# Sparse graph layers on one core: the candidates' presence as a sign on ScalarE, finds ahead of the count, edge products after the weighted sums

## The chip, the cores and the metric

The kernel runs on one core of one Trainium2 chip. The metric is the time of one execution on the device in microseconds; the median of three runs is compared. One further execution was profiled, and all rows of the trace come from it.

## What is computed

Two graph layers with a layer norm after each, on 4096 nodes of 128 features. The adjacency matrix `adj` is 4096 by 4096, sparse (about five entries in a row, the diagonal always among them), and its nonzero values are positive distances. Cut to what matters here:

```python
msg = x @ W + B
sens = exp(-(1/adj - 1)**2 / (2 * 0.5 * 0.5))
weights = where(adj < 1.0, sens, 0.0)
x = layernorm(x + weights @ msg)          # first layer
# second layer: three graph attention heads over adj and two GRU cells
x = layernorm(x + L1(x, adj, adj, ...))
```

A zero of `adj` weighs nothing, so the first layer is a sum over the few nonzeros of each row.

## The kernel before

**Stages.** A short stage makes the messages `msg` and stores them in HBM. The first stage (`extract`, about 30 to 450 us) reads `adj` once, 128 rows (one tile, 2 MB) at a time in 32 steps, finds the nonzeros of each row, packs them into a list of edges, and computes the first layer. The second stage (`logits`, `attention`) works from the edge lists and isn't touched by the change.

**The work on one tile** passes through the engines over several steps; step `t` of an engine serves tile `t` in its front part and older tiles in its later parts. All orders are written out by hand, one program for each engine, and semaphores tie them.

- VectorE (DVE), tile `t`: per quarter of a row the eight largest values (`max`, L535, L546, L547, L556), which of these 32 candidates are there (`there`, L560), their running count (`posf`, L565), their positions (four times `find`, L529), then from the products in `psB` the tile's base and middle (`pay` columns BASE and MID, L583), the rank of each candidate (L591), and the mask of edge slots `Q` (L596). For tile `t-1`: the packing of the edge list out of `psE` (`eo`, `kv`, a reduction) to the indices `idx` (L578). For tile `t-2`: the weights `wt` (L543).
- TensorE (PE): `hand_over(t-1)` packs the edges into `psE`; `turn(t, g)` transposes the sign matrix quarter by quarter; `place_edges(t)` (L808, L809) multiplies the count by two constant matrices into `psB`; `total(t-2)` (L828, L829, L832) adds x, the diagonal and the weighted messages of tile `t-2`. Its order in a step is hand over, turn 0, 1, 2, place, total, turn 3.
- ScalarE (ACT): `sign` of each quarter (L672), `keep` of each transposed quarter (L679), the distance `Q` from the middle (L754, it waits for L583), the exponential of the weights (L686, L689), and the layer norm of older tiles. `keep(t-1, 3)` stands after `sign(t, 0)`.
- GpSimd (POOL): `windows(t-2)` builds the selection matrices `S` (L466); `gather(t-1)` issues five indirect DMAs (L487) that fetch 128 message rows each by `idx`; `clear` zeroes the diagonal block of the tile two steps on, between the first and the second of them.
- SP: `load_rows(t)` issues the load of tile `t` into the buffer of tile `t-2` once VectorE has ended the finds of tile `t-2` (L311) and then loads the messages `mt` of tile `t-2` (L423) in the same queue.

`total(t)` waits for the selection matrices, the diagonal, all five gathers, `mt`, and the normalised tile `t-2`:

```python
pe.wait_ge(s_prod, t + 1)
pe.wait_ge(s_dg, t + 1)
pe.wait_ge(s_gath[b], 16 * CHUNKS * (h + 1))
pe.wait_ge(s_x[b], 16 * (h + 1))
```

Of the kernel before, what the change touches and what calls it, by code (L numbers as in the profile page):

```python
# [21 lines left out]
ALU = mybir.AluOpType  # L22
ACT = mybir.ActivationFunctionType
# [7 lines left out]
CAND = 8 * SEG  # L31
# [299 lines left out]
def extract(nc, ctx, sb, ps, sem, m, bufs, d, table_d, padded_d, msg_d):  # L331
# [49 lines left out]
    s_gath = [sem(f"s_gath{b}", ctx) for b in range(2)]  # L381
    names = ("s_off", "s_wt", "s_mid", "s_dist", "s_scan", "s_sign", "s_turn", "s_mask", "s_cnt", "s_base", "s_pay",
             "s_edge", "s_idx", "s_q", "s_sq", "s_exp", "s_prod", "s_sum", "s_dg", "s_kept", "s_neg", "s_var", "s_rs",
             "s_shift", "s_h", "s_ht", "s_htc", "s_v", "s_chain")
    (s_off, s_wt, s_mid, s_dist, s_scan, s_sign, s_turn, s_mask, s_cnt, s_base, s_pay,
     s_edge, s_idx, s_q, s_sq, s_exp, s_prod, s_sum, s_dg, s_kept, s_neg, s_var, s_rs,
     s_shift, s_h, s_ht, s_htc, s_v, s_ch) = (sem(n + "1", ctx) for n in names)
    names = ("s_zero", "s_none", "s_wl", "s_wt1", "s_wt2", "s_wc", "s_bl", "s_bias", "s_bc", "s_bt", "s_bad", "s_cntd")
    (s_zero, s_none, s_wl, s_wt1, s_wt2, s_wc, s_bl, s_bias, s_bc, s_bt, s_bad, s_cntd) = (
        sem(n + "w", ctx) for n in names)  # L390
# [121 lines left out]
    def _(dve):  # L512
        ch = Chain(dve, s_ch)

        def step(t, b, h):


            a = 1 - b
            scanned, packed, weighed = not over(t, NT), has(t, 1), has(t, 2)
            ch.restart()  # L520
            top, key, rank = (pay[:, b, at:at + CAND] for at in (VAL, KEY, RANK))
            ed = psE[:, a, 0:CHUNKS * SENT].rearrange("p (c y) -> p c y", y=SENT)
            if packed:
                record = m["rec_all"][:, t - 1, :]
                groups = m["rec_all"][:, t - 1, 0:REC * CHUNKS].rearrange("p (g c) -> p g c", c=CHUNKS)
            shape = [P, CHUNKS, KEPT]
            seg = lambda g: m["A"][:, b * N + g * SEGW:b * N + (g + 1) * SEGW]
            best = lambda g: pay[:, b, VAL + 8 * g:VAL + 8 * g + 8]
            find = lambda g: dve.max_index(pos[:, 8 * g:8 * g + 8], best(g), seg(g))  # L529
            if scanned:  # L530
                dve.wait_ge(s_off, t + 1)
                if not early(t, 2):
                    dve.wait_ge(s_kept, t - 1)
                dve.sem_inc(s_gv, 1)
                dve.max(best(0), seg(0))  # L535
            if weighed:
                dve.wait_ge(s_exp, t - 1)
                if not early(t, 4):
                    dve.wait_ge(s_prod, t - 3)
                    dve.wait_ge(s_dg, t - 3)  # L540
                dve.sem_inc(s_gv, 1)

                dve.scalar_tensor_tensor(wt[:, b, :], z[:, b, :], 1.0, e[:, b, :], ALU.is_lt, ALU.mult)\  # L543
                    .then_inc(s_wt, 1)
            if scanned:
                dve.max(best(1), seg(1))  # L546
                dve.max(best(2), seg(2))  # L547
            if packed:

                dve.wait_ge(s_edge, t)  # L550
                dve.sem_inc(s_gv, 1)
                ch.mark(dve.tensor_tensor(eo[:, :, :], ed[:, :, ERANK:ERANK + KEPT], spread(m["edge1"][:, :], 2, shape),
                                          ALU.is_equal))
                dve.tensor_copy(groups[:, RROW:RBASE + 1, :].rearrange("p g c -> p c g"), ed[:, :, EOWN:EOWN + 2])
            if scanned:
                ch.mark(dve.max(best(3), seg(3)))  # L556
            if scanned or packed:
                ch.wait()
            if scanned:
                ch.link(dve.tensor_scalar(there[:, :], top, 0.0, None, ALU.is_gt))  # L560
            if packed:
                ch.mark(dve.tensor_tensor(kv[:, :, :, :], ed[:, :, EKEY:EKEY + 2 * KEPT].rearrange(
                    "p c (g q) -> p c g q", g=2), spread(eo[:, :, :], 2, [P, CHUNKS, 2, KEPT]), ALU.mult))
            if scanned:
                dve.tensor_tensor_scan(posf[:, :], there[:, :], zero[:, :], 0.0, ALU.add, ALU.add).then_inc(s_cnt, 1)  # L565
                find(0)
            ch.wait()
            if packed:
                ch.mark(dve.tensor_reduce(groups[:, RKEY:RVAL + 1:RVAL, :].rearrange("p g c -> p c g"),
                                          kv[:, :, :, :], AX, ALU.add))  # L570
            if scanned:
                find(1)
            if packed:
                ch.wait()
                if not early(t, 3):
                    dve.wait_ge(s_sum, t - 2)
                    dve.sem_inc(s_gv, 1)
                dve.tensor_scalar(idx[:, a, :], groups[:, RKEY, :], -1.0, 0.0, ALU.add, ALU.max).then_inc(s_idx, 1)  # L578
                ch.mark(dve.tensor_scalar(z[:, a, :], record[:, RVAL * CHUNKS:RECS], TINY, None, ALU.max))
            if scanned:  # L580
                dve.wait_ge(s_base, t + 1)
                dve.sem_inc(s_gv, 1)
                dve.tensor_tensor(pay[:, b, BASE:MID + 1], psB[:, 0:2], m["shifted"][:, :], ALU.add).then_inc(s_mid, 1)  # L583
                find(2)
            if packed:
                ch.wait()
                dve.reciprocal(q[:, a, :], z[:, a, :]).then_inc(s_q, 1)
            if scanned:
                dve.wait_ge(s_mid, t + 1)
                dve.sem_inc(s_gv, 1)  # L590
                dve.scalar_tensor_tensor(rank, posf[:, :], pay[:, b, BASE:BASE + 1], there[:, :], ALU.add, ALU.mult)  # L591
                ch.link(find(3))
                dve.sem_inc(s_scan, 1)
                dve.wait_ge(s_dist, t + 1)
                dve.sem_inc(s_gv, 1)
                dve.tensor_scalar(Q[:, :], Q[:, :], posf[:, CAND - 1:CAND], None, ALU.is_lt)  # L596
                dve.tensor_tensor(key, pos[:, :], m["segoff"][:, :], ALU.add).then_inc(s_pay, 1)  # L597
# [62 lines left out]
    def _(act):  # L660
# [5 lines left out]
        def sign(t, b, g):  # L666
            if g == 0:
                act.wait_ge(s_off, t + 1)
            if not (early(t, 1) and g < 2):
                act.wait_ge(s_turn, SEG * t + g - 1)  # L670
            act.sem_inc(s_ga, 1)
            act.activation(sg[:, g % 2, :], m["A"][:, b * N + g * SEGW:b * N + (g + 1) * SEGW], ACT.Sign,  # L672
                           accum_out=m["signs"][:, t, g:g + 1]).then_inc(s_sign, 1)

        def keep(t, g):

            act.wait_ge(s_turn, SEG * t + g + 1)
            act.sem_inc(s_ga, 1)
            act.activation(m["maskT"][:, 8 * g:8 * g + 8, bass.ds(t * P, P)],  # L679
                           psT[:, g % 2, :].rearrange("p (j i) -> p j i", i=P), ACT.Copy,  # L680
                           scale=float(FP8_ONE)).then_inc(s_mask, 1)
# [45 lines left out]
        def step(t, b, h):  # L727
            scanned = not over(t, NT)
            if scanned:
                sign(t, b, 0)  # L730
                if not early(t, 1):
                    keep(t - 1, 3)
            elif not over(t, NT + 1):
                keep(t - 1, 3)
            if has(t, 4):
                normalise(t - 4, b, h - 2)
            if has(t, 2):
                diagonal(t - 2, b)
            if scanned:
                sign(t, b, 1)  # L740
                keep(t, 0)
            if has(t, 3):
                spread_of(t - 3, 1 - b)
            if scanned:
                sign(t, b, 2)
                keep(t, 1)
            if has(t, 5):
                keep_h(t - 5)
            if scanned:
                sign(t, b, 3)  # L750
                keep(t, 2)
                act.wait_ge(s_mid, t + 1)
                act.sem_inc(s_ga, 1)
                act.activation(Q[:, :], m["iota"][:, :], ACT.Abs, bias=pay[:, b, MID:MID + 1],  # L754
                               scale=2.0).then_inc(s_dist, 1)
            if has(t, 1):
                expo(t - 1, 1 - b)
# [4 lines left out]
    def _(pe):  # L762
# [81 lines left out]
        def step(t, b, h):  # L844
            if has(t, 1):
                hand_over(t - 1, 1 - b)
            if has(t, 6):
                values(t - 6)
            if has(t, 5):
                turn_h(t - 5, 1 - b)  # L850
            if t < NT:
                turn(t, 0)
                turn(t, 1)
                turn(t, 2)
                place_edges(t)
            if has(t, 2):
                total(t - 2, b, h - 1)
            if t < NT:
                turn(t, 3)

        for t in range(NT + 6):
# [1516 lines left out]
```

## Time and profile before

| | |
|---|---|
| median of 3 runs | 811.25 us (807.49 to 811.47) |
| the profiled execution | 812.06 us, its span 810.3 us |
| TensorE busy | 68% of the span |
| VectorE busy | 79% |
| ScalarE busy | 63% |
| GpSimd busy | 62% |
| mean granted TensorE clock | 0.780 of full speed |

A share of busy time is a mean over stages. In the first stage VectorE is busy nearly all the time; in the second it isn't. The times of the rows below are microseconds from the start of the span. A timeline row gives the start, the duration, the engine, the line, the operation with what it writes and reads, the count, and in brackets how long the engine had been idle and what ended that. A row of the windows view gives the stretch, its length, the busy time and count of TensorE, its weight loads, VectorE, ScalarE and GpSimd, then the granted TensorE clock as a share of full speed, the mean busy share of the 16 DMA engines, and the GB/s moved. A row of the tile view gives the shortest, median and longest duration in ns, then the first and the last start in us.

### The profile page before, as it was taken

How to read it: one execution, taken by the hardware profiler on the slowest of the kernel's cores; microseconds unless marked ns; L12 is line 12 of the kernel's file. 1: busy time of each engine (PE TensorE's matmuls, PEld its weight loads, DVE VectorE, ACT ScalarE, POOL GpSimd, SP SyncE). 2: the span in 40 equal slices, each digit the busy share in tenths (PEclk: the TensorE clock that was granted, in tenths of full speed). 3: DMA queues.
4: the chain of work that ended last, by engine and by line, in shares of the span. 5: the costliest groups of instructions: out<-in, count | busy, mean ns of one | idle time of the engine just before them, and what ended most of it. 6: DMA issues, size and time to landing. Idle time of an engine off the chain costs nothing. (4 is left out here: it accounts for less than half of the span.)

```text
span 810.3 us, 13419 instructions
## 1 busy us (share of the span) xinstructions
PE 553.8 (68%) x3703; PEld 425.0 (52%) x3703; DVE 640.2 (79%) x1693; ACT 507.7 (63%) x1116; POOL 501.6 (62%) x710
## 2 busy tenths in 40 slices
PE   4557566675766666665765554178999898898882
PEld 4546455574665555555654422155655565555562
DVE  2699999999999999999997040365888878888664
ACT  2487878888788887878876100144655555565634
POOL 2047787877778787787878401777777777850000
PEclk9755776857757676777767567578999999999987
DMA  7854665756566575665653141222222222210001
GB/s 246 217 200 154 224 203 182 242 155 234 178 204 213 173 239 165 225 197 187 222 163 88 28 108 9 53 51 51 54 50 47 48 62 49 60 34 14 13 14 39
DMA packets 52325, 103.22 MB, mean 127 GB/s; under 512 B 15891, under 2 KB 43046, under 8 KB 48166
## 3 DMA queue, kind: packets, MB, share of 16 engines
q1 hardware_dynamic: 42022, 81.12, 29.7%
q0 software_dynamic: 10240, 21.32, 13.0%
q8 instruction: 32, 0.52, 0.3%
q14 instruction: 31, 0.25, 0.1%
HBM read 96.05 MB, written 6.36 MB: 126 GB/s over the span
## 5 line engine op out<-in xcount | busy, mean ns | idle before, releaser
L487 POOL DMA_INDIRECT G<-messages,idx x160 | 161.7, 1011 | 90.8 <-DVE idx L578 55.8
L1561 POOL DMA_INDIRECT maskT<-node_table,idx_all x160 | 166.6, 1041 | 80.3 <-issue 79.4
L802 PE MATMUL psT<-identb,sg 128*128 128x128 bf16 x1024 | 97.6, 253 | 85.3 <-ACT sg L672 84.5
L529 DVE FIND_INDEX8 pos<-pay,A 128x8 uint32<-128x1024 f32 x128 | 155.3, 1213 | 0.0
L679 ACT ACTIVATE maskT<-psT 128x1024 bf16 (+1 forms) x128 | 130.5, 1020 | 31.5 <-PE psT L802 29.0
L672 ACT ACTIVATE sg<-A 128x1024 bf16<-128x1024 f32 x128 | 134.8, 1053 | 12.7 <-POOL A L449 6.7
L802 PEld LDWEIGHTS psT<-identb,sg 128*128 128x128 bf16 x1024 | 76.8, 115 | 106.9 <-ACT sg L672 97.6
L1961 PE MATMUL psS<-maskT 128*128 128x256 f32 x384 | 102.9, 423 | 20.7 <-DVE maskT L1669 20.7
L466 POOL TENSOR_SCALAR S<-iota,rec_all,wt 128x64 f32<-128x64 f32 x192 | 109.1, 578 | 0.1
L1961 PEld LDWEIGHTS psS<-maskT 128*128 128x128 f32 x384 | 78.4, 211 | 35.0 <-DVE maskT L1669 23.5
L828 PE MATMUL psY<-eye,yT 128*128 128x129 f32 x64 | 24.4, 483 | 62.6 <-issue 46.9
L832 PE MATMUL psY<-G,S 128*64 128x129 f32 x384 | 65.4, 431 | 0.0
L815 PE MATMUL psE<-pay,Q 128*128 128x91 f32 x320 | 55.8, 337 | 10.4 <-DVE pay L597 10.0
L815 PEld LDWEIGHTS psE<-pay,Q 128*128 128x128 f32 x320 | 52.3, 251 | 12.4 <-DVE pay L597 12.1
L1568 POOL TENSOR_TENSOR maskT<-maskT,power 128x4 f32<-128x4 f32 (+1 forms) x9 | 9.3, 1036 | 76.2 <-DVE maskT L1741 76.1
L832 PEld LDWEIGHTS psY<-G,S 128*64 128x64 f32 x384 | 52.6, 222 | 7.2 <-issue 7.0
L828 PEld LDWEIGHTS psY<-eye,yT 128*128 128x128 f32 x64 | 15.8, 308 | 64.7 <-issue 52.6
L1846 ACT ACTIVATE maskT<-maskT,rec_all 128x64 f32<-128x64 f32 x192 | 48.9, 334 | 0.0
L1908 ACT ACTIVATE maskT<-maskT 128x48 f32<-128x48 f32 x32 | 7.8, 243 | 63.7 <-DVE maskT L1615 63.7
L1669 DVE TENSOR_TENSOR maskT<-maskT 128x576 f32<-128x576 f32 x64 | 45.4, 750 | 0.2
L535 DVE MAX8 pay<-A 128x8 f32<-128x1024 f32 x32 | 39.2, 1224 | 6.9 <-POOL A L449 3.6
L1949 PEld LDWEIGHTS psL<-maskT 128*64 128x64 f32 x384 | 19.8, 145 | 47.0 <-DVE maskT L1594 27.4
(210 smaller groups left out, 1225.5 us busy)
## 6 DMA issues: line engine op xcount, KB each, us to landing
A<-in_adj SPq DMA_DIRECT2D x32, 2048.0 KB
G<-messages,idx POOLq DMA_INDIRECT x160
maskT<-node_table,idx_all POOLq DMA_INDIRECT x160, 2.8
messages<-A SPq DMA_DIRECT2D x8, 258.0 KB, 5.0
mt<-messages SPq DMA_DIRECT2D x32, 64.5 KB, 9.3
A<-in_x SPq DMA_DIRECT2D x4, 512.0 KB, 6.5
node_table<-hrow SPq DMA_DIRECT2D x32, 64.0 KB, 7.6
A<-node_table SPq DMA_DIRECT2D x1, 2048.0 KB, 10.9
```

The source lines that it names most:

```text
L466: last = pool.tensor_scalar(S[:, b, v, :], m["iota"][:, side * HALF:(side + 1) * HALF], m["rec_all"][:, t, RROW * CHUNKS + c:RROW * CHUNKS ...
L487: pool.indirect_dma_start(G[:, b, c, :], None, msg_d[:, :], bass.IndirectOffsetOnAxis(ap=idx[:, b, c:c + 1], axis=0))\
L529: find = lambda g: dve.max_index(pos[:, 8 * g:8 * g + 8], best(g), seg(g))
L672: act.activation(sg[:, g % 2, :], m["A"][:, b * N + g * SEGW:b * N + (g + 1) * SEGW], ACT.Sign, accum_out=m["signs"][:, t, g:g + 1]).then_ ...
L679: act.activation(m["maskT"][:, 8 * g:8 * g + 8, bass.ds(t * P, P)], psT[:, g % 2, :].rearrange("p (j i) -> p j i", i=P), ACT.Copy, scale=f ...
L802: last = pe.transpose(psT[:, g % 2, j * P:(j + 1) * P], sg[:, g % 2, j * P:(j + 1) * P], m["identb"][:, :])
L815: last = pe.matmul(psE[:, b, c * SENT:(c + 1) * SENT].rearrange("p (g y) -> p g y", y=7), Q[:, c * P:(c + 1) * P], pay[:, b, :].rearrange( ...
L832: last = pe.matmul(psY[side * HALF:(side + 1) * HALF, b, 0:SUM], S[:, b, v, :], G[:, b, v - side, :], start=False, stop=(v % 3 == 2))
L1561: pool.indirect_dma_start(G[:, t % GB, c, :], None, padded_d[:, :], bass.IndirectOffsetOnAxis(ap=e["idx"][:, t, c:c + 1], axis=0))\
L1669: last = dve.tensor_tensor(S[:, b, first:first + SIDE, HALF:K4 * HALF].rearrange("p v (k i) -> p v k i", i=HALF), spread(R[:, t % 4, first ...
L1846: last = act.activation(S[:, t % 2, v, 0:HALF], R[:, t % 4, v, :], ACT.Copy, scale=value(t, chunk_of(v)))
L1961: last = pe.matmul(psS[:, side * wide:(side + 1) * wide], G[:, t % GB, chunk_of(v), 0:P], S[:, t % 2, v, :], start=(v % SIDE == 0), stop=( ...
```

## The change

1. Presence of the candidates leaves VectorE. `there` was a comparison with zero (a `tensor_scalar`, L560, with a wait ahead and a wait behind it). It is now an activation `Sign` on ScalarE, which stands after `sign(t, 3)` and ahead of `keep(t, 2)` and waits for a new semaphore `s_top` of the last `max`. VectorE waits for it through a new semaphore `s_there`.
2. VectorE's order: the running count (the scan that makes `posf`) moves from ahead of the first find to behind the second; the third find moves ahead of the wait for `psB`; the fourth find moves ahead of the rank.
3. TensorE's order: `place_edges(t)` moves from ahead of `total(t-2)` to behind it.

```diff
             if scanned:
-                ch.mark(dve.max(best(3), seg(3)))
-            if scanned or packed:
+                dve.max(best(3), seg(3)).then_inc(s_top, 1)
+            if packed:
                 ch.wait()
-            if scanned:
-                ch.link(dve.tensor_scalar(there[:, :], top, 0.0, None, ALU.is_gt))
-            if packed:
                 ch.mark(dve.tensor_tensor(kv[:, :, :, :], ed[:, :, EKEY:EKEY + 2 * KEPT].rearrange(
                     "p c (g q) -> p c g q", g=2), spread(eo[:, :, :], 2, [P, CHUNKS, 2, KEPT]), ALU.mult))
             if scanned:
-                dve.tensor_tensor_scan(posf[:, :], there[:, :], zero[:, :], 0.0, ALU.add, ALU.add).then_inc(s_cnt, 1)
+                dve.wait_ge(s_top, t + 1)
+                dve.sem_inc(s_gv, 1)
                 find(0)
-            ch.wait()
             if packed:
+                ch.wait()
                 ch.mark(dve.tensor_reduce(groups[:, RKEY:RVAL + 1:RVAL, :].rearrange("p g c -> p c g"),
                                           kv[:, :, :, :], AX, ALU.add))
             if scanned:
                 find(1)
+                dve.wait_ge(s_there, t + 1)
+                dve.sem_inc(s_gv, 1)
+                dve.tensor_tensor_scan(posf[:, :], there[:, :], zero[:, :], 0.0, ALU.add, ALU.add).then_inc(s_cnt, 1)
...
             if scanned:
+                find(2)
                 dve.wait_ge(s_base, t + 1)
                 dve.sem_inc(s_gv, 1)
                 dve.tensor_tensor(pay[:, b, BASE:MID + 1], psB[:, 0:2], m["shifted"][:, :], ALU.add).then_inc(s_mid, 1)
-                find(2)
             if packed:
                 ch.wait()
                 dve.reciprocal(q[:, a, :], z[:, a, :]).then_inc(s_q, 1)
             if scanned:
+                ch.mark(find(3))
                 dve.wait_ge(s_mid, t + 1)
                 dve.sem_inc(s_gv, 1)
                 dve.scalar_tensor_tensor(rank, posf[:, :], pay[:, b, BASE:BASE + 1], there[:, :], ALU.add, ALU.mult)
-                ch.link(find(3))
+                ch.wait()
                 dve.sem_inc(s_scan, 1)
...
                 sign(t, b, 3)
+                act.wait_ge(s_top, t + 1)
+                act.sem_inc(s_ga, 1)
+                act.activation(there[:, :], pay[:, b, VAL:VAL + CAND], ACT.Sign).then_inc(s_there, 1)
                 keep(t, 2)
...
                 turn(t, 2)
-                place_edges(t)
             if has(t, 2):
                 total(t - 2, b, h - 1)
             if t < NT:
+                place_edges(t)
                 turn(t, 3)
```

## Rows read from the trace of the kernel before

**Rows 1.** Windows view: four steps of the first stage.

```profile
211.00:262.00 51.00, 35.75 (x260) 31.35 (x260) 49.14 (x105) 43.22 (x87) 39.81 (x65) 0.67 0.60 200
```

**Rows 2.** Timeline of VectorE, step 15.

```profile
218.75 0.55 DVE L596 TENSOR_SCALAR Q<-Q,posf 128x640 f32<-128x640 f32 x1 [0.26 <-DVE pos L529]
...
223.09 1.22 DVE L556 MAX8 pay<-A 128x8 f32<-128x1024 f32 x1
224.34 0.40 DVE L560 TENSOR_SCALAR there<-pay 128x32 f32<-128x32 f32 x1
224.78 0.45 DVE L562 TENSOR_TENSOR kv<-psE,eo 128x280 f32<-128x280 f32 x1
225.14 0.47 DVE L565 TENSOR_TENSOR_SCAN posf<-there,zero 128x32 f32<-128x32 f32 x1
225.53 0.06 DVE L529 MATCH_VALUE_LOAD pos<-pay,A 128x8 f32 x1
...
228.26 0.15 DVE L578 TENSOR_SCALAR idx<-rec_all 128x5 uint32 x1
...
228.39 0.15 DVE L583 TENSOR_TENSOR pay<-psB,shifted 128x2 f32<-128x2 f32 x1
...
229.96 1.21 DVE L529 FIND_INDEX8 pos<-pay,A 128x8 uint32<-128x1024 f32 x1
```

**Rows 3.** Tile view of `there`, VectorE, all 32 steps.

```profile
L560 DVE TENSOR_SCALAR there<-pay x32: 181/400/622, 30.8 to 429.6; 128x32 f32<-128x32 f32 x32
L565 DVE TENSOR_TENSOR_SCAN posf<-there,zero x32: 215/467/567, 31.0 to 430.4; 128x32 f32<-128x32 f32 x32
```

**Rows 4.** Timeline of GpSimd, steps 14 and 15.

```profile
216.02 1.11 POOL L487 DMA_INDIRECT G<-messages,idx  x1 [1.76 <-DVE idx L578]
...
217.75 0.99 POOL L487 DMA_INDIRECT G<-messages,idx  x1 [0.16 <-issue]
219.05 1.07 POOL L487 DMA_INDIRECT G<-messages,idx  x1 [0.30 <-issue]
...
221.68 0.95 POOL L487 DMA_INDIRECT G<-messages,idx  x1 [0.30 <-issue]
...
222.98 3.44 POOL L466 TENSOR_SCALAR S<-iota,rec_all,wt 128x64 f32<-128x64 f32 x6
...
228.70 1.11 POOL L487 DMA_INDIRECT G<-messages,idx  x1 [1.38 <-DVE idx L578]
```

**Rows 5.** Timeline of the SP queue, end of step 14.

```profile
218.95 0.43 SPq L311 DMA_DIRECT2D A<-in_adj  x1
219.43 0.44 SPq L423 DMA_DIRECT2D mt<-messages  x1
```

**Rows 6.** Windows view of one microsecond each, columns as in rows 1.

```profile
227.00:228.00 1.00, 0.10 (x1) 0.02 (x1) 1.00 (x3) 1.00 (x3) 0.26 (x1) 0.50 0.28 83
228.00:229.00 1.00, 0.53 (x2) 0.56 (x3) 1.00 (x6) 0.63 (x2) 0.30 (x1) 0.50 0.00 0
```

**Rows 7.** Timeline of TensorE, step 15.

```profile
226.15 0.53 PE L808 MATMUL psB<-posf,before 128*128 128x1 f32 x2
226.54 0.56 PE L809 MATMUL psB<-posf,center 128*128 128x1 f32 x2
228.47 0.77 PE L828 MATMUL psY<-eye,yT 128*128 128x129 f32 x2 [1.36 <-issue]
...
231.57 1.03 PE L802 MATMUL psT<-identb,sg 128*128 128x128 bf16 x8
```

**Rows 8.** Tile view of `mt`: time from issue to landing, all steps.

```profile
DMA to landing us min/median/max: 1.9/9.3/10.3
```

**Rows 9.** Timeline of ScalarE, step 15.

```profile
219.65 1.02 ACT L679 ACTIVATE maskT<-psT 128x1024 bf16 x1 [0.48 <-PE psT L802]
...
226.23 1.06 ACT L672 ACTIVATE sg<-A 128x1024 bf16<-128x1024 f32 x1
...
228.66 0.83 ACT L754 ACTIVATE Q<-iota,pay 128x640 f32<-128x640 f32 x1 [0.37 <-DVE pay L583]
```

More of the change, by code:

```diff
@@ L383, in extract @@
              "s_edge", "s_idx", "s_q", "s_sq", "s_exp", "s_prod", "s_sum", "s_dg", "s_kept", "s_neg", "s_var", "s_rs",
-             "s_shift", "s_h", "s_ht", "s_htc", "s_v", "s_chain")
+             "s_shift", "s_h", "s_ht", "s_htc", "s_v", "s_chain", "s_top", "s_there")
     (s_off, s_wt, s_mid, s_dist, s_scan, s_sign, s_turn, s_mask, s_cnt, s_base, s_pay,
      s_edge, s_idx, s_q, s_sq, s_exp, s_prod, s_sum, s_dg, s_kept, s_neg, s_var, s_rs,
-     s_shift, s_h, s_ht, s_htc, s_v, s_ch) = (sem(n + "1", ctx) for n in names)
+     s_shift, s_h, s_ht, s_htc, s_v, s_ch, s_top, s_there) = (sem(n + "1", ctx) for n in names)
     names = ("s_zero", "s_none", "s_wl", "s_wt1", "s_wt2", "s_wc", "s_bl", "s_bias", "s_bc", "s_bt", "s_bad", "s_cntd")
```

## The prediction, made before the change was run

> **What bounds the kernel now.** I read the page first, for the stages, then the windows view. In four steps of the first stage VectorE is busy 49.14 of 51.00 us [rows 1]; the other engines have several us to spare. A step takes (429.6 - 30.8) / 31 = 12.86 us by the first and last start of `there` [rows 3]. Next came the timelines of one step on every engine. On VectorE one operation follows the other; the only gap is 0.26 us ahead of `Q` [rows 2]. So VectorE's chain sets the step, and an edit that shortens it could pay 32 times.
>
> Then I asked what else is almost as long, because the change also reorders TensorE. I write E for the end of a step's last find: 218.75 - 0.26 = 218.49 for step 14 [rows 2]. In step 15 the placing products run at E + 7.7 and end at 227.10, E + 8.6, and the weighted sums start only at 228.47, E + 10.0, after 1.36 us of idle time that the profile calls issue [rows 7]. What releases them? The selection matrices were done at 222.98 + 3.44 = 226.42 [rows 4]. The last gather was issued by 222.63 [rows 4], but it is a transfer, and at 218.95, while the gathers were being issued, the 2 MB load of the next tile went out [rows 5]. The DMA engines are busy until some way into the stretch 227 to 228 (share 0.28) and idle in 228 to 229 (0.00) [rows 6]. `mt`, issued right behind the tile's load, lands 9.3 us later in the median [rows 8]: 219.43 + 9.3 = 228.7. This `mt` is for the next tile's sums, so it isn't the input waited for; it marks when the load ahead of it is through. My reading: the gathers issued after the load (the third at 219.05 to the fifth [rows 4]) lie in the DMA engines behind it, and the weighted sums start when they land, about 10.0 to 10.2 us after E. Today this costs nothing: nobody on VectorE waits for the weighted sums in that step, and the products for `psB` are ahead of them.
>
> **The presence and the finds.** Removed from VectorE: `there`. From max 3 to `there` is 1.25 us, to `kv` another 0.44, and `kv` to scan 0.36 [rows 2]. Behind a max of 1.22 an operation that doesn't wait would start after about 1.14 (operations overlap by 0.08, as the scan of 0.47 and the value load 0.39 after its start), so the removal saves 0.44 + 0.11 = 0.55 in this step; with `there` between 0.18 and 0.62 [rows 3] it is 0.3 to 0.75. The rank moves into the 0.26 of idle time behind the last find and costs nothing there, which saves its 0.13 ahead of it (from `pay` to the start of find 3 are 1.57, of which find 2 with its load takes 1.2 and the reciprocal and a load 0.24); were that cover gone, it would cost the 0.13 again. The scan is only moved; it takes 0.39 of the chain here and between 0.22 and 0.57 by itself [rows 3], and at its new place GpSimd's windows (until 226.42 [rows 4]) are over. The two new waits and increments: no row prices a semaphore increment alone; between 0 and the 0.11 of the wait ahead of `there`; I take 0, as the same pair ahead of L583 leaves only 0.13 from `idx` through two instructions [rows 2].
>
> For the spread of `there` the Trainium skill, SBUF — State Buffer, section "SBUF: two separate sides", says that VectorE and GpSimd share a pair of ports as an exclusive lock. By it the scan at its new place would stay near 0.22, by the median row it would take 0.47: 0.25 us, which the wait below swallows either way.
>
> So VectorE alone would need: E to max 3 4.60, to `kv` 1.14, to find 0 0.36, find 0, reduction and find 1 together 2.73 (225.53 to 228.26), scan 0.2 to 0.4, `idx` and `z` 0.13, find 2 1.20, then `pay` (0.07), reciprocal and value load (0.16) and find 3 (1.21): 11.9 us, or 12.05 with the 0.27 of the loop's branch in every second step. Against 12.86 the edit offers 0.8 us a step, 24 us in all, if nobody else is late.
>
> **`there` on ScalarE.** The activation stands behind `sign(t, 3)`, which starts 6.58 us after `keep(t-1, 3)` and takes 1.06 [rows 9]. An activation on 32 columns isn't in the rows; between 0.17 and 0.45, and I take 0.2 plus 0.2 for the semaphore. So `there` is ready 8.0 us after that keep. The keep itself stands behind `Q`, the exponential and `sign(t, 0)`: after `pay` I count 0.27 to `Q` (228.39 to 228.66 [rows 2, 9]), 0.8 for it, 0.8 for the exponential, 1.1 for the sign: 3.0 after `pay`, so E + 1.5. Then `there` is ready at E + 9.5, where find 1 ends at E + 8.85: the scan waits about 0.6 and `idx` comes at E + 9.8, as now (228.26, E + 9.8 [rows 2]). Alone this would eat most of the gain.
>
> **The placing products behind the weighted sums.** This is the term that decides. `pay` needs `psB`, and behind `pay` on VectorE stand the reciprocal, find 3, rank, `Q`, and the end of the step; on SP the next tile's load waits for that end, on ScalarE `Q` and the next signs. Now `psB` comes after:
> - weighted sums start at E + 10.0, their inputs as argued behind the tile's load. Fewer gathers will lie behind it (below), which may give 0.2;
> - the sums take 231.57 - 228.47 = 3.10 [rows 7];
> - the placing products take 0.39 + 0.56 = 0.95 at granted clock 0.50 (1.2 GHz), the level the clock has there [rows 6, 7];
> - semaphore to `pay` 0.1; `pay` to the end of find 3 1.44.
>
> Sum 10.0 + 3.10 + 0.95 + 0.1 + 1.44 = 15.6 us a step in place of 12.86, plus 2.7. `psB` is ready at E + 14.1, where VectorE arrives at about E + 11.1 with the late scan: a wait of 3 us in every step.
>
> **Does the gather stay behind the load?** With a step of 15.6 us the gathers have more time before the next load. The first is issued 0.44 after `idx` (228.26 to 228.70 [rows 2, 4]), so at E + 10.25; the fifth starts 5.66 later and takes 0.95 [rows 4]: E + 15.9 to 16.9, which is 0.3 to 1.3 after the next E. The load goes out 0.46 after E [rows 2, 5]. Today the second gather starts 1.20 before the load and the third 0.10 after it. The fifth would start 0.15 before it and end 0.8 after: nearer to the third, so I count it behind the load. One gather behind it holds the sums like three. But it is close. If it lands ahead of the load, that step's sums start right after turn 2, at 226.15 - 219.65 = 6.5 after the keep [rows 7, 9], E + 8.0, and the step takes 8.0 + 5.6 = 13.6. After so short a step three gathers are late again and the next step is long.
>
> Only steps 2 to 30 have both sums and a load that can hold them: 29. With nearly all long and one in ten short: 0.9 x 2.7 + 0.1 x 0.7 = 2.5, rounded up to 2.6 for the branch, times 29 = 75 us. Against the profiled execution: 812.06 + 75 = 887; the median lies 0.8 below that execution, so 887 minus 1, and with rounding I say 886.
>
> **Rivals.**
> - Long and short steps take turns, or mix half and half: (15.6 + 13.6) / 2 = 14.6, plus 1.7, times 29 = 50: 861. For it: the margin of the fifth gather is tenths of a us. Chance 0.25.
> - The gathers aren't held by the load: every step is 13.6, plus 0.7, times 29 = 20: 831. Against it: the sums start after the DMA engines fall idle [rows 6, 7]. The Trainium skill, DMA: Bandwidth & Descriptors, section "Queues, rings and completion order", says that a DMA engine takes turns between its queues packet by packet, by which a gather issued during the load would slip in early. By that rule the time is this rival's; here the last gather was issued by 222.63 and the sums waited until 228.47. Chance 0.08.
> - Faster, VectorE sets the step alone: 24 us less, 787. It needs `psB` at E + 10.6, so the sums by E + 10.6 - 0.1 - 0.95 - 3.1 = E + 6.45, so `keep(t-1, 3)` at about E. For it: VectorE has no slack today and all its edits shorten it. Against it: the sums start at E + 10.0, and the keep at 219.65 is E + 1.2 [rows 9]. From E + 7.2 on it is no gain. Chance 0.05.
> - No change: the saved 0.8 meets a wait of the same size. Sums at E + 7.3. Chance 0.03.
>
> **How the numbers follow.** Forecast 0.59: 886, own range 871 to 901 (one step in three short: plus 2.07, times 29 = 60, 871; all 29 long with the sums at E + 10.4: plus 3.1, 90, 901). Half and half 0.25: 861, and with the sums 0.45 earlier in each step 848. The three other cases hold 0.16 and are left out: the range is 848 to 901. About 0.5% (4 us) is what a measurement of this kernel tells from no change. Slower 0.59 + 0.25 + 0.08 = 0.92; same 0.03; faster 0.05.
>
> **What would show it.** In the profile after: `there` gone from VectorE; VectorE's busy share in the first stage down to about 12 of 15.6; a new idle time ahead of L583's line of about 3 us a step, ended by TensorE's placing products; the weighted sums at E + 10 and the products right behind them; `idx` at E + 9.8; the tile's load 15 us apart. ScalarE waits for `pay` ahead of `Q` for 3 us too. The second stage is unchanged. The prediction is wrong if the sums start earlier than E + 8.5 in most steps (the gathers then weren't behind the load), or if `psB` is ready before find 2 ends.

## The result: 865 us, slower by 6.8%

| | before | changed |
|---|---|---|
| median | 810.81 us (807.49 to 811.47, 4 runs) | 865.17 us (862.95 to 866.67, 4 runs) |
| span of the profiled execution | 810.3 us | 863.1 us |
| VectorE busy in the whole span | 79% | 73% |
| mean granted TensorE clock | 0.780 | 0.710 |

The ratio is 1.0677, 95% interval 1.0639 to 1.0715. The forecast was 886 us, the range 848 to 901: right side, inside the range, 21 us too high.

**Where the time went.** The same window as [rows 1], in the changed kernel:

```profile
211.00:262.00 51.00, 35.69 (x225) 31.46 (x226) 40.95 (x86) 36.67 (x75) 35.47 (x58) 0.57 0.53 170
```

VectorE is busy 40.95 of 51 us where it was 49.14. It no longer sets the step; it waits. The waits in the first stage (window 50 to 470 us; total us, times, the longest):

```profile
POOL G L487 <- DVE idx L579: 90.0, 29, 8.9
ACT Q L759 <- DVE pay L585: 81.9, 29, 5.1
...
DVE pay L585 <- PE psB L814: 45.2, 28, 3.9
...
DVE posf L573 <- ACT there L755: 26.3, 27, 1.2
```

Two waits on VectorE are new: 45.2 us for the placing products and 26.3 us for the presence. I write E for the end of a step's last find, as in the prediction. From the ends of the finds, steps 2 to 30 took 12.81 us on average before and 14.71 now; 1.90 times 29 is 55 us, and the span grew by 52.8. The lower mean clock of TensorE is not the cause: the sums took 3.05 us where they had 3.10 [rows 7].

One step in full, step 13, E = 213.48. VectorE (compare [rows 2]):

```profile
212.26 1.22 DVE L529 FIND_INDEX8 pos<-pay,A 128x8 uint32<-128x1024 f32 x1
...
218.05 1.22 DVE L556 MAX8 pay<-A 128x8 f32<-128x1024 f32 x1
219.18 0.43 DVE L559 TENSOR_TENSOR kv<-psE,eo 128x280 f32<-128x280 f32 x1
...
221.14 1.22 DVE L529 FIND_INDEX8 pos<-pay,A 128x8 uint32<-128x1024 f32 x1
223.60 0.23 DVE L573 TENSOR_TENSOR_SCAN posf<-there,zero 128x32 f32<-128x32 f32 x1 [1.24 <-ACT there L755]
223.78 0.17 DVE L579 TENSOR_SCALAR idx<-rec_all 128x5 uint32 x1
...
226.91 0.16 DVE L585 TENSOR_TENSOR pay<-psB,shifted 128x2 f32<-128x2 f32 x1 [1.56 <-PE psB L814]
...
227.12 1.22 DVE L529 FIND_INDEX8 pos<-pay,A 128x8 uint32<-128x1024 f32 x1
```

TensorE in the same step (compare [rows 7]): the sums start at E + 9.2, the products follow them, and `pay` follows 0.15 us after the products' end at 226.76.

```profile
221.27 0.62 PE L807 MATMUL psT<-identb,sg 128*128 128x128 bf16 x8 [2.35 <-ACT sg L674]
222.64 0.77 PE L833 MATMUL psY<-eye,yT 128*128 128x129 f32 x2 [0.74 <-issue]
...
225.74 0.59 PE L813 MATMUL psB<-posf,before 128*128 128x1 f32 x2
226.19 0.57 PE L814 MATMUL psB<-posf,center 128*128 128x1 f32 x2
```

Turn 2 was through at 221.89, so TensorE stood ready for 0.74 us. The gathers that the sums wait for (GpSimd, compare [rows 4]), then the tile's load between them (SP, compare [rows 5]), then the windows view around the start of the sums (compare [rows 6]):

```profile
212.48 0.95 POOL L487 DMA_INDIRECT G<-messages,idx  x1 [0.30 <-issue]
213.74 0.95 POOL L487 DMA_INDIRECT G<-messages,idx  x1 [0.30 <-issue]
214.99 0.94 POOL L487 DMA_INDIRECT G<-messages,idx  x1 [0.30 <-issue]
```

```profile
213.94 0.43 SPq L311 DMA_DIRECT2D A<-in_adj  x1
```

```profile
221.00:222.00 1.00, 0.62 (x8) 0.45 (x8) 1.00 (x3) 1.00 (x3) 0.20 (x1) 0.96 0.53 168
222.00:223.00 1.00, 0.36 (x2) 0.39 (x3) 0.36 (x1) 1.00 (x3) 0.00 (x0) 0.50 0.06 16
```

Again the sums start when the DMA engines have fallen idle. The trace's records of single DMA transfers say which gathers were held. The gather issued at 212.48 moved its first data at 214.14. The one issued at 213.74, 0.20 us ahead of the load, did so only at 218.50, and the one issued at 214.99 at 220.14; the load's own data moved from 215.00 to 222.07. The last of the five landed at 222.06, and the sums started 0.58 us later. In every step from 2 to 30 of the kernel before they started 0.76 to 1.27 us after the last gather landed, in the changed kernel 0.49 to 0.86 in all but steps 3, 5 and 30.

There is a step in the same trace where no gather is behind the load: in step 3 (E = 68.33) the fifth gather was issued at 67.49, 1.29 ahead of the load, and the sums started at E + 8.0, right behind turn 2. That step took 12.86 us. The fifth gather, the load, the sums:

```profile
67.49 0.94 POOL L487 DMA_INDIRECT G<-messages,idx  x1 [0.30 <-issue]
```

```profile
68.78 0.43 SPq L311 DMA_DIRECT2D A<-in_adj  x1
```

```profile
76.30 0.74 PE L833 MATMUL psY<-eye,yT 128*128 128x129 f32 x2
```

### The profile page after: what moved, and what is told of

Its sections match the earlier page's. It is cut to its first block and busy times, and to the rows that moved or that the text cites. A ratio compares the mean times of both kernels' runs of the same rounds, so it can differ in the third digit from the quotient of the medians.

```text
span 863.1 us, 13515 instructions
## 1 busy us (share of the span) xinstructions
PE 603.2 (70%) x3703; PEld 470.1 (54%) x3703; DVE 627.2 (73%) x1661; ACT 507.8 (59%) x1148; POOL 497.0 (58%) x710
## 5 line engine op out<-in xcount | busy, mean ns | idle before, releaser
L487 POOL DMA_INDIRECT G<-messages,idx x160 | 159.5, 997 | 130.2 <-DVE idx L579 95.2
L1566 POOL DMA_INDIRECT maskT<-node_table,idx_all x160 | 164.6, 1029 | 80.2 <-issue 79.4
L807 PE MATMUL psT<-identb,sg 128*128 128x128 bf16 x1024 | 115.9, 293 | 71.2 <-ACT sg L674 70.4
L807 PEld LDWEIGHTS psT<-identb,sg 128*128 128x128 bf16 x1024 | 104.4, 143 | 81.1 <-ACT sg L674 78.4
L820 PE MATMUL psE<-pay,Q 128*128 128x91 f32 x320 | 77.1, 427 | 56.2 <-DVE pay L599 56.2
L1966 PE MATMUL psS<-maskT 128*128 128x256 f32 x384 | 99.6, 413 | 21.7 <-DVE maskT L1674 21.7
L820 PEld LDWEIGHTS psE<-pay,Q 128*128 128x128 f32 x320 | 69.6, 324 | 64.2 <-DVE pay L599 64.2
L1966 PEld LDWEIGHTS psS<-maskT 128*128 128x128 f32 x384 | 76.4, 206 | 35.1 <-DVE maskT L1674 24.5
L759 ACT ACTIVATE Q<-iota,pay 128x640 f32<-128x640 f32 x32 | 26.5, 828 | 87.6 <-DVE pay L585 87.6
L833 PE MATMUL psY<-eye,yT 128*128 128x129 f32 x64 | 23.6, 470 | 28.7 <-issue 15.5
## 6 DMA issues: line engine op xcount, KB each, us to landing
mt<-messages SPq DMA_DIRECT2D x32, 64.5 KB, 8.6
```

Of the source, the lines that this page charges most:

```text
L487: pool.indirect_dma_start(G[:, b, c, :], None, msg_d[:, :], bass.IndirectOffsetOnAxis(ap=idx[:, b, c:c + 1], axis=0))\
L807: last = pe.transpose(psT[:, g % 2, j * P:(j + 1) * P], sg[:, g % 2, j * P:(j + 1) * P], m["identb"][:, :])
L820: last = pe.matmul(psE[:, b, c * SENT:(c + 1) * SENT].rearrange("p (g y) -> p g y", y=7), Q[:, c * P:(c + 1) * P], pay[:, b, :].rearrange( ...
L1566: pool.indirect_dma_start(G[:, t % GB, c, :], None, padded_d[:, :], bass.IndirectOffsetOnAxis(ap=e["idx"][:, t, c:c + 1], axis=0))\
L1966: last = pe.matmul(psS[:, side * wide:(side + 1) * wide], G[:, t % GB, chunk_of(v), 0:P], S[:, t % 2, v, :], start=(v % SIDE == 0), stop=( ...
```

## The experiments

Nine kernels ran. The kernel before had medians of 808.98, 805.97 and 809.22 us beside the three groups; each ratio is against its own.

**1. The products back ahead of the sums.**

```diff
                 turn(t, 2)
+                place_edges(t)
             if has(t, 2):
                 total(t - 2, b, h - 1)
             if t < NT:
-                place_edges(t)
                 turn(t, 3)
```

> The changed kernel with the placing products back ahead of the weighted sums on TensorE; everything else of the change stays. Theory (the products wait behind sums that start when the tile's load lets the gathers through): psB is ready about 1.3 us behind the scan, before find 2 ends, so VectorE's idle time ahead of L585 goes. The presence on ScalarE is still late, so a step is about 12.7 us against 12.81 before and 14.7 with the change: about 807 us, 800 to 812. Rival (the late presence and the count behind find 1 cost the time): still over 840 us.

Measured: 823.47 us, ratio 1.018 (1.0145 to 1.0215). The order on TensorE was worth about 40 us of the loss (1.0677 less 1.018, of 809), so the rival, by which the late presence is the whole cause, is out. But the size I expected, 807, was missed by 16, and the kernel is still slower than before. The waits (window 60 to 440) and one row of TensorE's timeline say why:

```profile
PEld psB L813 <- DVE posf L573: 56.7, 29, 2.2
...
DVE posf L573 <- ACT there L755: 32.8, 28, 2.0
```

```profile
221.53 0.59 PE L813 MATMUL psB<-posf,before 128*128 128x1 f32 x2 [1.57 <-DVE posf L573]
221.98 0.56 PE L814 MATMUL psB<-posf,center 128*128 128x1 f32 x2
222.41 0.78 PE L833 MATMUL psY<-eye,yT 128*128 128x129 f32 x2
```

Now the sums wait behind the products, the products for the count, the count for the presence on ScalarE, and the presence stands behind `keep(t-1, 3)`, which needs turn 3, which is behind the sums. That is a loop: 13.3 us a step.

**2. The products behind the sums, nothing else.** The diff is the reverse of the one above, on the kernel before.

> The kernel before with one edit alone: the placing products behind the weighted sums; presence and finds as before. Theory: pay stands ahead of find 2 here, so 2.85 us of VectorE's work lie behind psB in place of 1.43; with sums at E + 8.5 to 9.3 a step is 15.5 to 16.4 us, so 880 to 900 us, more than with the whole change. Rival (the order on TensorE is hidden by other work and VectorE's edits cost the time): within 10 us of before, 811.

Measured: 888.27 us, ratio 1.0987 (1.0949 to 1.1026): the one edit costs 79 us, more than the whole change. A step takes 15.5 us, at the edge of the expected 15.5 to 16.4. VectorE's wait (window 60 to 460):

```profile
DVE pay L583 <- PE psB L809: 79.3, 26, 3.9
```

**3. The presence on VectorE again, products behind the sums.**

```diff
                 dve.wait_ge(s_top, t + 1)
                 dve.sem_inc(s_gv, 1)
+                dve.tensor_scalar(there[:, :], top, 0.0, None, ALU.is_gt).then_inc(s_there, 1)
                 find(0)
...
-                act.wait_ge(s_top, t + 1)
-                act.sem_inc(s_ga, 1)
-                act.activation(there[:, :], pay[:, b, VAL:VAL + CAND], ACT.Sign).then_inc(s_there, 1)
```

> The changed kernel with the presence made on VectorE again, between kv and find 0; the products stay behind the sums. Theory: VectorE's wait for the presence (28 us in all) goes, but the wait for psB grows by as much; the gathers come 0.5 us earlier in the step, which can only put more of them ahead of the load: 850 to 868 us. Rival (the late presence costs the time): 830 us or less.

Measured: 857.26 us, ratio 1.0586 (1.0552 to 1.0619). The wait for the presence is gone and the one for `psB` has grown from 45.2 to 69.9 us. With the products behind the sums, the presence on ScalarE costs about 7 us by the ratios (1.0677 less 1.0586, intervals apart):

```profile
DVE pay L586 <- PE psB L812: 69.9, 28, 3.8
```

**4. Half of each tile's load.**

```diff
-    sp.dma_start(half_of(m, t % 2), adj_d[t * P:(t + 1) * P, :]).then_inc(s, 16)
+    if t < 2:
+        sp.dma_start(half_of(m, t % 2), adj_d[t * P:(t + 1) * P, :]).then_inc(s, 16)
+    else:
+        sp.dma_start(half_of(m, t % 2)[:, 0:N // 2], adj_d[t * P:(t + 1) * P, 0:N // 2]).then_inc(s, 16)
```

> The changed kernel, but from tile 2 on only the left half of each tile is loaded (1 MB in place of 2; the right half keeps what tiles 0 and 1 left there), so the weights and edges of the right half are not those of the input. All instructions of the engines stay. Theory (the gathers lie behind the tile's load): the load is through some 3 us earlier, the sums start right behind turn 2 at about E + 8 and a step is 13.4 to 13.7 us: 828 to 838 us. Rival (the sums wait for something other than the transfers): no change, 865 us.

Measured: 830.38 us, ratio 1.0268 (1.0231 to 1.0305): 33 us back (1.0677 less 1.0268), though every engine does the same work. The DMA engines are idle from 222 on, and the sums start at 224.01 while turn 2 still runs:

```profile
221.00:222.00 1.00, 0.38 (x5) 0.19 (x2) 1.00 (x2) 0.88 (x2) 1.00 (x2) 0.91 0.60 180
222.00:223.00 1.00, 0.00 (x0) 0.00 (x0) 1.00 (x3) 1.00 (x3) 1.00 (x3) 1.00 0.00 0
```

```profile
223.55 0.62 PE L810 MATMUL psT<-identb,sg 128*128 128x128 bf16 x8 [2.17 <-ACT sg L677]
224.01 0.44 PE L836 MATMUL psY<-eye,yT 128*128 128x129 f32 x2
```

So the load's length is what holds the sums. A step takes 13.61 us; what is left of the loss, 21 us, I put down to the sums and products, which are on the path even when nothing holds them.

**5. The same half load in the kernel before.** The same diff.

> The kernel before, but from tile 2 on only the left half of each tile is loaded, so the weights and edges of the right half are not those of the input. Theory (before the change nobody on VectorE's chain waits for the sums): the sums start earlier in the step, but the time stays within 5 us of 809. Rival (the load's size counts in any order, through the tile's arrival or a shared resource): 10 to 35 us faster, as it was for the changed kernel.

Measured: 809.57 us, ratio 0.9992 (0.997 to 1.0014). The sums start 1.65 us earlier in a step (mean of steps 2 to 30, E + 8.65 in place of E + 10.30) and the time doesn't move. Before the change the sums' start was off the path; the change put it on.

**6. Both undone: presence on VectorE and products ahead.** The diffs of 1 and 3 together; the order of finds, count and rank stays.

> The changed kernel with the presence made on VectorE between kv and find 0 and the placing products ahead of the sums: what stays of the change is VectorE's order of finds, count and rank. Theory (VectorE's chain sets the step once psB and the presence are early): the wait ahead of the presence, the rank's 0.13 and part of the scan go, a step is 12.3 to 12.5 us against 12.81: 796 to 803 us. Rival (the loop over ScalarE and TensorE, turn 3 to turn 3, sets the step as in the run with the products ahead, 13.4): 820 us or more.

Measured: 785.82 us, ratio 0.9746 (0.9716 to 0.9776), better than I expected. A step is 12.13 us, with the presence still on VectorE.

```profile
L564 DVE TENSOR_SCALAR there<-pay x32: 175/418/706, 30.9 to 408.5; 128x32 f32<-128x32 f32 x32
L574 DVE TENSOR_TENSOR_SCAN posf<-there,zero x32: 198/199/209, 33.4 to 411.6; 128x32 f32<-128x32 f32 x32
```

**7. As 6, the presence behind find 0.**

```diff
-                dve.tensor_scalar(there[:, :], top, 0.0, None, ALU.is_gt).then_inc(s_there, 1)
                 find(0)
+                dve.tensor_scalar(there[:, :], top, 0.0, None, ALU.is_gt).then_inc(s_there, 1)
```

> As the run before it, but the presence stands behind find 0, so nothing waits for the last max. Theory: VectorE alone needs 12.0 to 12.3 us a step: 787 to 796 us, a few us under the run before it. Rival (something else, TensorE's hand over or GpSimd, is due at 12.4): the same as the run before it.

Measured: 782.66 us, ratio 0.9701 (0.9676 to 0.9725). The intervals of 6 and 7 touch, so the 3 us between them are not shown. The presence itself became cheap (why is open, see the port below):

```profile
L565 DVE TENSOR_SCALAR there<-pay x32: 153/166/327, 32.5 to 409.1; 128x32 f32<-128x32 f32 x32
```

**8. The presence earlier on ScalarE, products ahead.**

```diff
+                act.wait_ge(s_top, t + 1)
+                act.sem_inc(s_ga, 1)
+                act.activation(there[:, :], pay[:, b, VAL:VAL + CAND], ACT.Sign).then_inc(s_there, 1)
                 sign(t, b, 3)
-                act.wait_ge(s_top, t + 1)
-                act.sem_inc(s_ga, 1)
-                act.activation(there[:, :], pay[:, b, VAL:VAL + CAND], ACT.Sign).then_inc(s_there, 1)
```

> The changed kernel with the placing products ahead of the sums and the presence on ScalarE ahead of sign 3 in place of behind it, so 1.05 us earlier. Theory (with the products ahead the late presence closes a loop turn 3, keep 3, presence, count, products, sums, turn 3 of 13.4 us): the loop falls to about 12.4 and VectorE's own chain is 12.0: 795 to 804 us against 823. Rival (the loop isn't what sets that run's step): within 5 us of 823.

Measured: 788.31 us, ratio 0.9775 (0.975 to 0.98), 33 us under run 1 by the ratios. VectorE's wait for the presence fell to 3.2 us in 10 waits. The loop was real, and one place in ScalarE's order opened it. Against run 6, with the presence on VectorE, nothing is gained: the intervals of the ratios, 0.975 to 0.98 and 0.9716 to 0.9776, overlap. From `kv` to the value load of find 0 VectorE took 0.34 us here and 0.60 in run 6 (means of steps 2 to 30); the wait for the presence and for its semaphore at the scan gave that back.

**9. The same, products behind the sums.**

> The changed kernel with one edit: the presence on ScalarE ahead of sign 3; the placing products stay behind the sums. Theory (behind the sums it is psB that sets the step, and VectorE's wait for the presence only moves into its wait for psB): 855 to 866 us, as the run with the presence on VectorE. Rival (the late presence costs by itself in either order, as it did with the products ahead, 35 us): 835 us or less.

Measured: 859.78 us, ratio 1.0589 (1.0529 to 1.0649). VectorE waits 64.5 us for `psB` and 1.8 for the presence. The place of the presence is worth 33 us with the products ahead; with them behind it is about 7 by the ratios, and as the intervals of this run and of the changed kernel overlap a little, that isn't shown.

## Why the prediction was right in its mechanism and high in its size

**VectorE sets the step before the change, and its edits alone pay.** Right in the total. The sum said 12.05 us a step, 24 us in all, for a VectorE without the presence. The kernel that it describes is run 8: 12.19, of which about 0.16 is waiting, and 18 us. But the same total came in run 6 with the presence kept on VectorE (12.13, 20 us), so the removal, priced at 0.3 to 0.75 a step, is not what pays: the new order is. Half a load changed nothing in the kernel before (run 5).

**The placing products behind the sums decide.** Right, by runs 1 and 2.

**The five terms of the step**, forecast and then measured as the mean of steps 2 to 30:

| term | forecast | measured |
|---|---|---|
| E to the start of the sums | 10.0 | 9.14 |
| the sums, to the products' start | 3.10 | 3.05 |
| products and semaphore, to `pay` | 1.05 | 1.09 |
| `pay` to the end of find 3 | 1.44 | 1.43 |
| step | 15.6 | 14.71 |

Four terms hold; the mis-sized one is the first. I had taken 10.0 to 10.2 from steps in which three gathers were issued after the load (their mean over steps 2 to 30 is 10.30) and wrote that fewer of them "may give 0.2" and that one holds the sums "like three"; the sums start 1.16 earlier than before. In the changed kernel two are held in most steps, the fourth, issued a little ahead of the load, and the fifth behind it (213.74 and 214.99 against 213.94 above). Where three are held the last lands at E + 9.4, in these steps at E + 8.6 (means). `mt`, in the queue right behind the load, came through earlier as well; its median was 9.3 [rows 8]:

```profile
DMA to landing us min/median/max: 1.9/8.6/10.0
```

By this term the forecast was 0.86 x 29 = 25 us too high; the 2.6 a step that I used, short steps counted in, stands against 1.90 measured, which makes 20. That the sums wait for the last gather, and that the load holds it, is shown (the records above, run 4). That fewer held gathers land earlier fits the changed kernel's steps (fifth gather from E + 1.2 to 1.4: sums from E + 8.6 to 9.3; E + 2.6: E + 9.6), but neither their number nor their time was varied by itself, so it stays argued.

**VectorE's wait for `psB`.** I forecast 3 us a step; it was 45.2 / 28 = 1.6. `psB` came 0.9 earlier, with the sums, and VectorE reached the wait 0.5 later, as the presence was late.

**Long and short steps.** I gave short steps a tenth. In 3 of 29, steps 3, 5 and 30 (12.86, 13.85 and 13.48 us), the fifth gather was issued ahead of the load and the sums started right behind turn 2. The measured time lies near the 861 of the rival in which half of the steps are short, but for another reason: the other 26 steps averaged 14.9. The fifth gather started 1.5 us after E on average where I had 0.3, well behind the load: with a step 0.9 shorter and `idx` at E + 10.2 there was no tie to break.

**The presence on ScalarE.** I said it would come 7.64 after `keep(t-1, 3)`'s start, plus 0.4, and that the count would wait 0.6. It waited 26.3 / 27 = 1.0. ScalarE in step 13:

```profile
214.85 1.00 ACT L681 ACTIVATE maskT<-psT 128x1024 bf16 x1
...
218.52 1.02 ACT L681 ACTIVATE maskT<-psT 128x1024 bf16 x1 [1.00 <-PE psT L807]
...
223.22 0.23 ACT L755 ACTIVATE there<-pay 128x32 f32<-128x32 f32 x1
```

It starts 8.37 after the keep, as the first keep of the tile now waits 1.00 for turn 0. The duration, 0.23, is within my 0.17 to 0.45. I called this wait harmless beside `psB`'s, and the presence on ScalarE cost about 7 us there (run 3). What I did not see is that with the products ahead it would set the step by a loop (run 1): my 807 for that run left it out, and the sums start at E + 11.5 behind the late count.

**The rival by the rule of the queues** (831 us). The Trainium skill, DMA: Bandwidth & Descriptors, section "Queues, rings and completion order", has a DMA engine alternate between its queues packet by packet; from this the rival took it that the sums start right behind turn 2. In step 13 the last gather was issued by 215.93 and the sums started at 222.64, so a gather issued during the load did not slip in early. The trace agrees with the page in part: the two held gathers moved data from 218.50 on, before the load's ended at 222.07, but over 3 us after the load's began. With the load halved the time was 830.38, this rival's 831: the rival priced a world without the hold, and the hold is there.

**The port.** `there` takes 0.42 in the median in run 6 and, one find later, 0.17 in run 7. The scan at its new place takes 0.20, where it had 0.47 [rows 3]. The Trainium skill (SBUF — State Buffer, section "SBUF: two separate sides") describes an exclusive lock on ports that VectorE and GpSimd share. With it the trace agrees for the scan, which had an operation of GpSimd's windows beside it in 30 of 32 steps before and in none now, and for `there` in run 6, which had one beside it in 30. It does not for `there` in run 7: in 27 of 32 steps one was running beside it too. One such step, VectorE, then GpSimd:

```profile
215.62 0.20 DVE L565 TENSOR_SCALAR there<-pay 128x32 f32<-128x32 f32 x1
```

```profile
212.81 3.37 POOL L466 TENSOR_SCALAR S<-iota,rec_all,wt 128x64 f32<-128x64 f32 x6
```

So why `there` became cheap stays open. I priced the moved scan at 0.2 to 0.4 in VectorE's own sum; in run 6 the next operation starts 0.12 behind the scan's start (mean).

## What to carry to other kernels

Before an operation on the bound engine's chain is put behind another on a second engine, ask when that other really starts and what holds it, also where the trace shows its lateness costing nothing: here an idle time called issue was a transfer held by a 2 MB load. An operand that is moved to an idle engine is late by that engine's order, not by its own 0.23 us; look for the loop it closes. A total that comes out doesn't confirm its terms: run 6 gave the time without the removal that the sum counted on. VectorE's new order of finds, count and rank, kept without the other two edits, gave 2.5 to 3%.

## What the runs showed of the hardware that was not expected

Tenths of a microsecond decide whether a gather of 128 rows gets past a 2 MB load. Among the changed kernel's gathers issued within 1.6 us of a load, those whose issue started 0.74 us or more ahead of the load's moved their first data 1.64 to 1.67 us later; those that started 0.58 ahead or later took 2.87 to 5.19. The last gather of step 3, issued from 67.49, 1.29 ahead, didn't hold the sums; the last of step 13, issued from 214.99, 1.05 behind, landed with the load's last data.

A `tensor_scalar` on 32 columns took 0.15 to 0.33 us at one place in VectorE's order (run 7) and 0.18 to 0.71 at another (run 6), with GpSimd's windows running beside it at both.
